# A decoder layer on one core: the last group's scatters paired, one weight copy moved up, eleven identity products added

**Profiler page.** The page is one execution under the profiler, slowest core; times in us unless marked ns, Lnnn a source line. Parts: engine busy times, 40 slices in busy tenths (PEclk is TensorE's granted clock), DMA queues, the critical chain, the costliest instruction groups (busy, mean ns, idle before and its releaser), DMA issues.

```text
span 603.2 us, 15181 instructions
## 1 busy us (share of the span) xinstructions
PE 576.2 (96%) x5479; PEld 529.2 (88%) x5479; DVE 432.7 (72%) x1214; ACT 432.1 (72%) x1514; POOL 306.9 (51%) x328
## 2 busy tenths in 40 slices
PE   7978999999999999999999999999999999999993
PEld 7867998998999899988899898988998988899893
DVE  3868666878686768766877777676857459689773
ACT  2668778777876777676867687768776876777771
POOL 3544653365336743475256544563365336246774
PEclk9998999999999999999999999999999999999998
DMA  7530000000000000010000000000040021252530
GB/s 153 136 76 14 18 2 1 15 19 2 1 15 28 28 2 14 19 33 6 14 20 26 11 2 15 19 19 2 24 136 20 7 65 37 68 144 80 151 101 15
DMA packets 24955, 23.52 MB, mean 39 GB/s; under 512 B 7007, under 2 KB 22497, under 8 KB 24880
## 3 DMA queue, kind: packets, MB, share of 16 engines
q1 hardware_dynamic: 21520, 15.96, 10.1%
q0 software_dynamic: 2784, 6.32, 3.0%
q10 hardware_dynamic: 576, 0.26, 0.6%
HBM read 15.03 MB, written 7.95 MB: 38 GB/s over the span
## 4 chain that ended last, share of the span: by engine, by line
PE 67%; ACT 16%; DVE 10%; DMA 3%; issue 2%; POOL 1%; SPq 1%; POOLq 0%; DVEq 0%
PE bank L1451 8%; PE bank L1429 8%; PE bank L1416 8%; PE bank L1440 8%; PE bank L1277 7%; ACT prob L1147 7%; PE bank L1279 6%; PE bank L1278 6%; PE bank L1565 4%; PE bank L1295 2%; PE bank L1397 2%; PE bank L1582 2%; ACT probT L1153 2%; PE bank L1283 2%; ACT L1118 1%
## 5 line engine op out<-in xcount | busy, mean ns | idle before, releaser
L1147 ACT ACTIVATE prob<-bank,mneg 128x128 f32<-128x128 f32 x512 | 183.3, 387 | 65.1 <-DVE mneg L866 64.9
L604 POOL TENSOR_TENSOR prob<-prob,rden 128x512 f32<-128x512 f32 x124 | 126.6, 1041 | 102.7 <-DVE rden L873 102.6
L1147 ACT ACTIVATION_READ_ACCUMULATOR prob<-bank,mneg 128x1 f32 x512 | 115.3, 225 | 0.0
L1153 ACT COPY probT<-bank 128x512 f32<-128x512 f32 x128 | 77.6, 608 | 16.3 <-PE bank L1429 15.6
L866 DVE TENSOR_REDUCE mneg<-bank 128x4 f32<-128x512 f32 x128 | 83.0, 670 | 2.7 <-PE bank L1416 2.5
L1429 PE MATMUL bank<-ident,prob 128*128 128x128 f32 x512 | 78.4, 276 | 1.8 <-ACT probT L1153 0.7
L543 POOL TENSOR_TENSOR rstd<-var_eps,neg_half 128x4 f32<-128x4 f32 x24 | 24.7, 1030 | 99.1 <-DVE var_eps L700 99.1
L1429 PEld LDWEIGHTS bank<-ident,prob 128*128 128x128 f32 x512 | 59.8, 142 | 8.4 <-issue 2.9
L1416 PE MATMUL bank<-kT,qT 64*128 64x128 f32 x1024 | 65.9, 279 | 0.0
L1416 PEld LDWEIGHTS bank<-kT,qT 64*128 64x128 f32 x1024 | 59.8, 188 | 5.8 <-issue 2.5
L1451 PE MATMUL bank<-xwo,oT 128*128 128x128 f32 x512 | 63.7, 277 | 0.4 <-issue 0.4
(11 more groups left out here) (225 smaller groups left out, 1391.3 us busy)
## 6 DMA issues: line engine op xcount, KB each, us to landing
prob<-routed SPq DMA_DIRECT2D x39, 128.5 KB, 2.3
s_work<-in_x_dram SPq DMA_DIRECT2D x8, 256.0 KB, 2.9
ctx_nat<-in_ctx_dram SPq DMA_DIRECT2D x8, 192.0 KB, 2.6
routed<-blank SPq DMA_DIRECT2D x9, 128.5 KB, 3.5
s_work<-in_L_ffn_rt_gate_dram SPq DMA_DIRECT2D x1, 1024.0 KB, 5.5
s_work<-in_L_ffn_rt_up_dram SPq DMA_DIRECT2D x1, 1024.0 KB, 9.5
prob<-in_L_xattn_Wq_dram SPq DMA_DIRECT2D x1, 512.0 KB, 6.8
xwo<-in_L_xattn_Wo_dram SPq DMA_DIRECT2D x1, 512.0 KB, 9.7
```

The costliest lines, as they stand in the source:

```text
L604: nc.gpsimd.tensor_tensor(view, view, spread(rden[:, m % 2, c * NC:(c + 1) * NC], 2, S), ALU.mult)\
L1147: last = nc.scalar.activation(prob[:, m % 2, p * S:(p + 1) * S], score_bank[c][:, i * S:(i + 1) * S], ACT.Exp, bias=mneg[:, m % 2, p:p + 1 ...
L1153: nc.scalar.copy(probT[:, m % 2, c * 512:(c + 1) * 512], made(r1, ("T", m, c))[:])\
```

**Old kernel.**

| what | value |
|---|---|
| median of three runs | 604.29 us |
| the profiled execution, its own time / its span | 604.9 us / 603.2 us |
| TensorE busy, mean granted clock | 576.2 us (96%), 0.993 |
| GpSimd busy | 306.9 us (51%) |
| tail: last entry of the second table that the loads need, end | 558.16 us |
| tail: last scatter lands, first second-round load issues | 561.34, 561.79 us |
| tail: GpSimd's issues from 550.75 to 577.74 us | every 1.29 us, 22 of them |
| tail: last output write issues | 596.09 us |
| front: granted clock from 45 to 47, 47 to 48, 48 to 49, 49 to 51 us | 0.63, 0.50, 0.54, 1.00 |

**Computes.**

```
x = x + attn(layernorm(x))                # linear attention, 16 heads of 8, with gating; 32 sequences of 128 tokens
x = x + xattn(layernorm(x), ctx)          # softmax attention to 128 context rows, 16 heads of 64
h = layernorm(x).reshape(-1, 128)         # 4096 tokens
x = x + shared_swiglu(h) + routed(h)      # 8 experts, each token goes to its best one (argmax), times sigmoid(top logit)
...
routed: g = (h*score) @ rt_gate[e]; u = (h*score) @ rt_up[e]; y = (silu(g) * u) @ rt_down[e]
```

**Patch.** Three things. In the tail's list for GpSimd, the last group's four scatters stand at two tiles instead of four. ScalarE's copy of the first tile's gate and up weights, with its waits and register load, stands ahead of the last copy of turned probabilities (beat (31, 3)) instead of behind it; the two helpers move up unchanged. Eleven identity products are added in the front: three at beat (-5, 2), five at (-2, 0), three at (-4, 2).

```diff
-        POOL_TAIL = {1: ["rstd"], 7: ["record"], 10: ["scatter 0"], 11: ["scatter 1"], 12: ["scatter 2"],
-                     13: ["scatter 3"]}
+        POOL_TAIL = {1: ["rstd"], 7: ["record"], 10: ["scatter 0", "scatter 1"], 11: ["scatter 2", "scatter 3"]}
...
+                    if (n, b) == (B - 1, NC - 1):
+                        act.wait_ge(table, TABLE_1)
+
+                        act.wait_ge(s_ready, 4 * (B - 2))
+                        act.wait_ge(wr_in, 16 * 3)
+                        held[0] = weights_of(0)
+                        copy_weights(0)
...
                     if live(n) and not exps_first:
                         empty_T(n, b)
...
-            act.wait_ge(table, TABLE_1)
-
-            act.wait_ge(s_ready, 4 * (B - 2))
-            act.wait_ge(wr_in, 16 * 3)
-            held[0] = weights_of(0)
-            copy_weights(0)
             empty_PV(B - 1, 0)
             empty_PV(B - 1, 1)
...
                     if (n, b) == (-5, 2):
-                        stay_awake(8)
+                        stay_awake(11)
+                    if (n, b) == (-2, 0):
+                        stay_awake(5)
                     if (n, b) == (-6, 2):
                         stay_awake(2)
                     if (n, b) == (-4, 2):
-                        stay_awake(9)
+                        stay_awake(12)
```

More of the change, by code:

```diff
@@ L1168, in empty_qk, with weights_of, copy_weights @@
                                ps[:].rearrange("p (k n) -> p k n", k=2)).then_inc(r1.emptied["act"], 1)
+            def weights_of(j):
+                if j == ROUND1:
+                    act.wait_ge(table, TABLE_2)
+                half, i = (0, j) if j < ROUND1 else (1, j - ROUND1)
+                return load_one(mybir.EngineType.Activation, gu_tab[0:1, half, i:i + 1], (E - 1) * 2 * I)
+            held = {}
+            def copy_weights(j):
+                if j >= 3:
+                    act.wait_ge(gu_ready, j - 2)
+                nc.scalar.copy(w4[j % 3], rt_gu[:, bass.ds(held.pop(j), 2 * I)])
+                if j + 1 < TILES:
+                    held[j + 1] = weights_of(j + 1)
             bc = lambda v: v.partition_broadcast(P)
```

**Effect.** The edit hardly moved the run time (-0.31%).

The changed kernel takes 601.83 us in the median of seven runs (601.37 to 603.02), against 604.29 us before (603.37 to 604.79, seven runs). The ratio is 0.9969 with a 95% interval of 0.9959 to 0.9979: 1.9 us faster by the ratio, while the two medians lie 2.46 us apart. The profiled execution took 601.83 us with a span of 600.1 us. Three of the 29 runs of the kernel before that stand beside the experiments took 807 us and more at a mean granted clock of 0.66 or less, and no ratio uses them.

What follows compares the result with a forecast made beforehand. The prediction took GpSimd's output writes, 1.29 us apart, to bind at the end. Its sum was 604.29 - 1.64 + 0.05, about 602.7 us, with 601.5 to 604.0 in 8 of 10 cases.

Steps and rivals of the forecast that it cites:

- its two places: Tail, GpSimd: the paired last scatter issues two places earlier, near 555.9 us instead of 558.47, landing near 558.8.
- that term: Head of the second round: TensorE's 1.76 us of waits for loaded rows go; 1.64 us reaches the end.
- the 1.64: End of the tail: GpSimd's writes bind at 1.29 us spacing, so the last one comes 1.64 us earlier.
- the forecast 602.7: Whole kernel: predicted time 602.7 us, 601.5 to 604.0 in 8 of 10 cases.
- The weight copy: ScalarE before the first routed tile: last copy of turned probabilities slips perhaps 0.45 us; neither gain nor loss.
- The identity products' own time: TensorE's front: three overrun idle time by under 0.1 us, five by 0.2, swallowed by the low part's wait.
- the 0.05 us that the prediction's sum adds: The 0.05 us added in the predicted sum, 604.29 - 1.64 + 0.05.
- The step that failed: Front, near 45.5 us: the clock's fall follows a 2.02 us wait for the sigmoids, which was to stay.

**Why the prediction was right, and where a step of it failed.**

**The main cause.** Pairing the last group's scatters made the kernel faster by taking away two waits of TensorE at the head of the second round. With the scatters paired alone the ratio to the kernel before was 0.9968 (0.9956 to 0.9980), the same as for the whole change, 0.9969 (0.9959 to 0.9979). The chain is short: the loads of the second-round tiles wait for the last scatter to land; GpSimd issues its indirect DMAs in order, one every 1.29 us without a pause; with one output write instead of three between the first scatter and the last, the last one leaves two places earlier. (The prediction counted two writes there before; the trace has three, at 552.02, 554.60 and 557.17 us, and its two places are right.) Measured from the turn of the tail's first tile, TensorE's transpose of its records, the loads started 557.89 - 524.51 = 33.38 us on instead of 561.79 - 525.90 = 35.89, 2.51 us earlier. TensorE then needed them later than they came.

**The size of that term.** The prediction took 1.76 us of TensorE's waiting as lost and let 1.64 us reach the end, because GpSimd's own total is unchanged and its writes would bind at the end. It does not write out the 1.64; 34 steps of (577.74 - 550.75) / 21 = 1.2852 us from the first scatter at 550.75 end at 594.45, and that is 1.64 us ahead of the last write's 596.09. Measured from the first tile's turn, TensorE's last turn came 1.81 us earlier in the changed kernel, and the last write's issue 1.69 us (1.73 us with the scatters alone). By the ratio the whole change brings 604.29 us to 602.4, 0.3 us under the forecast 602.7. That GpSimd binds showed too: from the first scatter to the last write it issues 35 DMAs with the bare 0.30 us between them. A further TensorE saving behind that first scatter would not shorten the kernel without taking issues off GpSimd.

One figure of the landing can be put beside a page. The last scatter landed 2.87 us after its issue in the kernel before, and 2.65 to 3.09 us in three other traces with the four scatters apart; the median of the 32 scatters of the kernel before is 2.8 us. The Trainium skill's page "DMA: Bandwidth & Descriptors", section "Anatomy of one DMA — SWDGE (gpsimd) path", gives about 2.0 us plus the bytes over 436 GB/s for a DMA that GpSimd issues; for 128 rows of 1,028 bytes that is an estimate of 2.3 us, less than the traces show.

**The weight copy.** The copy of the first tile's weights moved ahead of ScalarE's last copy of turned probabilities was foretold as neither gain nor loss, since it would delay that copy by some 0.45 us into time that the first tile's landing covers. In timed runs it was so: with the copy moved alone the copy of turned probabilities started 1.11 us behind its product instead of 0.64 (523.56 less the product's start at 522.92), 0.47 us later, TensorE waited 0.21 us for it and then as long again for the first tile's rows, and the ratio was 1.0003 (0.9994 to 1.0012).

The traces show a small loss elsewhere. From the second group's gated turn (TensorE's transpose of its gated linear attention, 58.25 us before) to the first routed tile's turn it took 467.92 us in the changed kernel and 468.17 us with the copy moved alone, but 467.65 or 467.66 us in all four kernels whose copy stands where it stood. Most of it grows evenly along the loop of beats, far ahead of the copy: to the eighth group's gated turn it is 371.54 and 371.60 us against 371.33 to 371.36. ScalarE's exponentials take 387 and 388 ns there against 386. Why is open, and the timed runs, with an interval of 0.4 us faster to 0.7 us slower, cannot settle it.

**The identity products' own time.** They were foretold to overrun TensorE's idle time by under 0.1 us where three are added and by 0.2 us where five are, the second swallowed by a wait just behind (for the low part, one of the two terms into which the input is split). In the changed kernel the turn behind the first three came 24.37 - 21.91 = 2.46 us after the identity products' start instead of 2.39. From the turn ahead of the five to the first query product it took 33.78 - 32.25 = 1.53 us instead of 1.37, and to the product that needs the low part 2.13 us instead of 2.12. The prediction does not speak of the other three, ahead of the turn at 32.94 us: from their start to that turn it took 2.70 us before and after. From the start of the first identity products at 21.91 us to the first product of the softmax attention's scores it is 15.49 us, 15.48 before, so nothing was lost, and the 0.05 us that the prediction's sum adds measured 0.01.

**The step that failed** is the one that said "the clock's fall near 45.5 follows a 2.02 us wait for the sigmoids, which stays" and so gave the identity products no gain. The wait stayed (2.03 us), but in the trace the clock did not fall. In the two traces with the added products the granted clock was 1.00 from 45 to 49 us, and the stretch from the first score product to the gated turn took 19.19 and 19.20 us; in the kernel before it was 0.57 and 20.17 us. In timed runs the products alone gave a ratio of 0.9991 (0.9982 to 0.9999), about 0.5 us where the sum had 0.05 us of loss. That the clock gave this half microsecond is argued from the traces and not shown. Nor is it seen in the whole change: the scatters alone were as fast, and the single ratios (0.9968, 0.9991, 1.0003) would add up to 2.3 us where the whole gave 1.9, a gap inside their intervals.

**What stays open** is what the clock's fall costs in an ordinary execution, and whether the added products prevent it. Filling the sigmoid wait itself with eight products held the clock in the trace and made that stretch as short, 19.21 us, yet its timed runs were level with the kernel before, 1.0003 (0.9994 to 1.0012). With the scatters alone the clock fell as well and the stretch took 19.49 us. So the price seen in one trace is not settled by another.

The timed runs have no trace, but each has its mean granted clock, and an estimate can be made from it. In the six traces the clock is below 1.00 only in the fall at 45 us, which takes 0.3% off the mean, and behind TensorE's last products, which takes 0.4 to 0.6%. A run at 0.994 or more then most likely had no fall, and one at 0.993 or less most likely had one. By this estimate the kernel before ran without the fall in 7 of 26 runs, and with it in 19; the medians of the two sorts are 603.59 and 603.91 us, 0.3 us apart (0.0 to 0.8 us in the smaller sets of the other kernels). With the products alone 6 of 12 runs still had the fall, and of the changed kernel 5 of 7. So it seems that the fall comes and goes in one and the same kernel, and the traces' clean 1.00 with the added products may be chance.

**The rest of the traces' difference** is not the change's. The first score product came at 38.08 us before and at 37.40 us after, but also at 37.13, 37.49 and 37.62 us in three kernels whose program is that of the kernel before up to there. So the start moves by almost 1 us from one execution to the next.

**What to carry to other kernels.**

When a load waits for the last of several DMAs from one in-order engine, look at what stands between them in that engine's line: here moving them ahead of two output writes left the engine's total as it was and was worth two places of 1.29 us, of which 1.7 us reached the end. Then ask what binds next; here the engine that issues the DMAs does. Compare two traces by stretches between common events, not by their spans: 3.1 us of span held 1.7 us of change, 0.7 us of start and 1.0 us of a clock that stayed up in this trace, less 0.3 us lost between. And look at the mean clock of the timed runs before a clock seen in one trace is put down to the change.

**What the hardware showed that was not expected.**

The granted clock fell to half (0.50 from 47 to 48 us, so 1.2 of 2.4 GHz) behind the 2.02 us wait in the traces of the kernel before, of the scatters alone and of the copy alone, and stayed at 1.00 behind the same wait in the two traces with more identity products between 22 and 34 us. Between 31 and 34 us TensorE was busy 2.07 us before and the whole 3.00 us with them. So what TensorE did before may matter for a fall that looks like the answer to one wait. With one trace of each kernel this is a pattern, not a proof, and the mean clocks of the timed runs (7 of 26 runs of the kernel before at 0.996, 19 at 0.991 to 0.993) speak for a fall that comes and goes without any change. The Trainium skill's page "TensorE: Matmul & The Clock Gate", section "What's actually happening", says that the throttled state is the default and that activity releases it; the traces agree so far as more activity went with a clock that stayed up, and do not show why the same wait should pass in one and not in the other.
